# Cross-attention with a spiking feed-forward: Q products of two groups two quarters earlier, the b_o addition in other quarters, 32 dummy matmuls at the first rows

### What is the reference?

```python
# x, ctx: 16 batches x 128 tokens x 256; 16 heads of 16; feed-forward width 1024
Q, K, V = proj(layernorm(x), w_q, b_q), proj(ctx, w_k, b_k), proj(ctx, w_v, b_v)
attn = softmax(einsum('bhsd,bhtd->bhst', Q, K) / sqrt(16))
x = x + (einsum('bhst,bhtd->bhsd', attn, V) merged over heads) @ w_o.T + b_o
h = square(relu(layernorm(x) @ W_fc.T)); y = h @ W_proj.T
# five steps of a leaky integrate-and-fire cell on y, threshold 1, beta 0.9
x = x + (number of spikes) / 5
```

### What was edited?

The Q products of the groups with index 2 and 3 move two quarters forward, with their split and their stacking transfers; the transposes of the normalised x of group 2 move one quarter forward. The b_o addition moves three quarters back for the first two groups and one forward for the others. 32 dummies of 120 columns stand in front of TensorE's wait for the first m_rows transfer.

```diff
-    WARM_UP, WARM = 56, 8
+    WARM_UP, WARM, WARM_ROWS = 56, 8, 32
...
-    LEAD_NORM, LEAD_XT, LEAD_V = [0, -5, -4], [0, -5, -4], [0, 2]
-    LEAD_QK, LEAD_V_C = [[0, 0], [0, 1]], [-2, 2]
+    LEAD_NORM, LEAD_XT, LEAD_V = [0, -5, -4], [0, -5, -3], [0, 2]
+    LEAD_XB = [-3, -3] + [1] * (G - 2)
+    LEAD_QK, LEAD_V_C = [[0, 0, 2, 2], [0, 1]], [-2, 2]
...
-                g = group_at(u, T_XB)
+                g = lead_at(u, T_XB, LEAD_XB)
                 if g is not None:
                     if g == 0:
                         pool.wait_ge(bias_o_done, 1)
...
                     g, k = divmod(n, GB)
+                    if i == 0:
+                        warm(WARM_ROWS)
                     if q == 0:
                         pe.wait_ge(mrow_in, 16 * (n + 1))
```

### What did one profiled run look like?

How to read it: one execution, slowest core, us unless ns; L and a number is a source line. 1 busy time by engine, 2 the same in 40 slices (tenths; PEclk the granted TensorE clock), 3 DMA queues, 4 the chain that set the end, 5 groups by cost and what they waited for, 6 DMA issues and landing times.

```text
span 259.3 us, 6284 instructions
## 1 busy us (share of the span) xinstructions
PE 237.4 (92%) x2388; PEld 221.3 (85%) x2388; DVE 190.5 (73%) x369; ACT 149.8 (58%) x294; POOL 133.6 (52%) x222
## 2 busy tenths in 40 slices
PE   6889999798697999999999999999799899999990
PEld 6889899797597899989998999899798799999980
DVE  5697879899765866589776979697869848653616
ACT  3764757547737676767676666566456465435430
POOL 6416598787882569158935594548335515030000
PEclk9999999999979999999999999999999999999997
DMA  5799337514403240324042403231100010010111
GB/s 178 236 307 247 80 112 196 146 45 121 128 3 104 62 124 3 104 63 126 0 144 63 119 8 90 78 89 36 45 0 4 2 43 0 3 41 0 44 40 40
DMA packets 22410, 21.24 MB, mean 82 GB/s; under 512 B 3046, under 2 KB 22118, under 8 KB 22374
## 3 DMA queue, kind: packets, MB, share of 16 engines
q1 hardware_dynamic: 22329, 20.82, 28.6%
q10 hardware_dynamic: 51, 0.01, 0.0%
HBM read 7.47 MB, written 2.10 MB: 37 GB/s over the span
## 4 chain that ended last, share of the span: by engine, by line
PE 70%; DVE 18%; issue 3%; SPq 3%; DMA 3%; ACT 2%; POOL 1%; POOLq 0%; DVEq 0%; ACTq 0%
PE p_y L941 18%; PE p_mm L830 5%; PE p_g L830 5%; PE p_g L832 5%; PE p_g L831 5%; PE p_mm L831 5%; PE p_mm L832 5%; PE p_s L873 4%; PE p_st L902 4%; DVE row_max L716 3%; DVE qk_rest L758 3%; PE p_t L839 2%; SPq L348 2%; DMA Q<-parts 2%; PE p_o L1052 2%
## 5 line engine op out<-in xcount | busy, mean ns | idle before, releaser
L941 PE MATMUL p_y<-w_proj_raw,h_act 128*128 128x256 f32 x240 | 58.9, 385 | 0.0
L716 DVE TENSOR_REDUCE row_max<-p_s 128x4 f32<-128x512 f32 x52 | 35.6, 685 | 30.0 <-PE p_s L873 27.9
L423 POOL TENSOR_TENSOR prob<-prob 128x512 f16<-128x512 f32 x32 | 38.0, 1186 | 37.7 <-ACT prob L503 37.7
L941 PEld LDWEIGHTS p_y<-w_proj_raw,h_act 128*128 128x128 f32 x240 | 43.3, 191 | 4.5
L503 ACT ACTIVATE prob<-p_st 128x512 f32<-128x512 f32 x64 | 38.1, 595 | 13.0 <-PE p_st L902 9.4
L830 PE MATMUL p_g<-x_hi,w_fc_hi 128*128 128x256 f32 x128 | 39.4, 308 | 0.0
L831 PE MATMUL p_g<-x_lo,w_fc_hi 128*128 128x256 f32 x128 | 36.2, 283 | 0.0
L832 PE MATMUL p_g<-x_hi,w_fc_lo 128*128 128x256 f32 x128 | 36.1, 282 | 0.0
L543 ACT ACTIVATE h_act<-p_g 128x512 f32<-128x512 f32 x32 | 19.0, 595 | 29.1 <-PE p_g L832 29.1
L787 DVE TENSOR_TENSOR prob<-prob 128x512 f16<-128x512 f32 x32 | 27.5, 860 | 0.0
L830 PEld LDWEIGHTS p_g<-x_hi,w_fc_hi 128*128 128x128 f32 x128 | 24.4, 191 | 0.3
(11 more groups left out here) (132 smaller groups left out, 625.4 us busy)
## 6 DMA issues: line engine op xcount, KB each, us to landing
K<-parts SPq DMA_DIRECT2D x42, 128.0 KB, 2.4
Q<-parts SPq DMA_DIRECT2D x42, 128.0 KB, 2.4
ctx_raw<-ctx_t SPq DMA_DIRECT2D x8, 256.0 KB, 2.6
out<-X SPq DMA_DIRECT2D x7, 256.0 KB, 2.1
X<-x SPq DMA_DIRECT2D x1, 1024.0 KB, 8.5
w_fc_raw<-wfc_t SPq DMA_DIRECT2D x1, 1024.0 KB, 9.9
w_proj_raw<-wproj_t SPq DMA_DIRECT2D x1, 1024.0 KB, 8.6
X<-x SPq DMA_DIRECT2D x2, 256.0 KB, 3.8
```

What stands on the lines that cost most here:

```text
L423: nc.gpsimd.tensor_tensor(prob_lo[:, i % PB, :], prob[:, i % PB, :], prob_hi[:, i % PB, :], ALU.subtract).then_inc(plo_pool_done, 1)
L716: nc.vector.tensor_reduce(row_max[:, n % 3, HQ * q:HQ * (q + 1)], scores(i), AX.X, ALU.max).then_inc(max_done, 1)
L941: return nc.tensor.matmul(y_bank(g, k), h_act[:, buf, j, S * k:S * (k + 1)], W_raw["proj"][:, 2 * i + j, :], start=2 * i + j == 0 and (k = ...
```

### How fast was the old version?

| what | before |
|---|---|
| time, median of 2 runs | 263.21 us (262.58 to 263.85) |
| profiled execution: its time / its span | 261.07 us / 259.3 us |
| TensorE matmuls busy | 237.4 us (92%) |
| VectorE / ScalarE / GpSimd busy | 190.5 / 149.8 / 133.6 us |
| chain that ended last | PE 70%, DVE 18%, issue 3%, SyncE's queue 3%, DMA 3% |

### Faster or slower?

The kernel now needs 1.5% more time.

The changed kernel takes 266.38 us (median of 11 runs, 263.90 to 267.66) against 262.72 us (10 runs) before: 3.66 us more, ratio 1.0148 with a 95% interval of 1.0101 to 1.0194. The profiled executions lie 4.83 us apart (265.90 and 261.07 us), since the one of before is at the fast end of its runs; the traces are therefore used for where time goes, the medians for how much.

What follows compares the result with a forecast made beforehand. TensorE's instruction order was taken as the bound (busy 92% of the span); gains of 4.8 us against 2.2 us at the first rows gave −2.6 us, 260.5 us, range 257.8 to 263.2 us.

Steps and rivals of the forecast that it cites:

- Both waits for Q's transfers go, 3.5 us, and the clock stays up, 1.3 us, all on TensorE's path.: First-pass scores, first quarters of third and fourth groups: waits on Q's stacking transfers vanish, −3.5 us; with clock, gains 4.8 us.
- Full clock without the wait, 1.3 us.: After the second Q wait, TensorE ran 4 us at granted clock 0.67; without the wait, full clock saves 1.3 us.
- The first rows come 2.6 us later, at a cost of 2.2 us.: At TensorE's first rows: transposes and 32 dummies delay them to 31.1 us, 0.45 us only moved; cost +2.2 us.
- The b_o additions move with slack on both sides: 0.: On GpSimd: the moved b_o additions have slack on both sides, so they cost 0.
- It ends slower if the K transfers, now last in SyncE's queue, take over the wait for Q.: In SyncE's queue: K transfers, last of twelve, replace the Q wait; start cost and VectorE crowding remain, about 265.5 us.

### Why was the prediction wrong?

The prediction was 260.5 us, 2.6 us less than before; it became 3.7 us more. The main cause: two of the three parts of the change cost time, and the third, which was to pay for them, gained nothing. The 32 dummies (matmuls whose results nobody uses) cost 2.2 us: 262.41 to 264.60 us when they are added to the moved Q products, and 262.87 to 265.09 us when they are added alone. The moved b_o additions cost 1.8 us when they are added last (264.60 to 266.38 us), and putting back that of the second group alone takes all of it away (264.26 us). The move of the Q products alone changed nothing (262.41 against 262.87 us, ratio 0.9992, 0.9958 to 1.0025).

- "Both waits for Q's transfers go, 3.5 us, and the clock stays up, 1.3 us, all on TensorE's path." This step failed. With the Q products moved alone the waits did go, but other waits took their place. Less the half microsecond that the earlier transposes were to cost (the normalised x at 28.91 against 28.44 us), the prediction makes this part about −4.3 us; it measured −0.5 us (262.41 against 262.87 us), within the noise. The error was to count only the waits that end, and not what the moved work had covered. ScalarE's order sets when the exponential of a quarter is done: after a copy of K's product and the normalisation. TensorE's scores of the next quarter wait for that exponential, and the 1.43 us of Q products had filled the time. In quarter 11 of the kernel before (a quarter is four heads of one batch, and all engines walk one list of quarters), TensorE's Q products and ScalarE's work end almost together:

```profile
56.90 0.39 PE L902 MATMUL p_st<-Q,K 99*128 99x128 bf16 x4
...
56.88 0.84 ACT L565 ACTIVATE parts<-p_mm,bias_qk 128x256 bf16<-128x256 f32 x2 [1.09 <-PE p_mm L832]
57.60 1.09 ACT L490 ACTIVATE xn<-X,shift,rstd 128x256 f32<-128x256 f32 x2
58.59 0.59 ACT L503 ACTIVATE prob<-p_st 128x512 f32<-128x512 f32 x1
...
57.32 0.36 PE L830 MATMUL p_y<-xt_hi,w_q_hi 128*128 128x256 f32 x1
...
58.69 0.28 PE L832 MATMUL p_y<-xt_hi,w_q_lo 128*128 128x256 f32 x1
```

In the changed kernel the middle copy of Q's parts, waiting for VectorE, stands in front as well, and TensorE has nothing to do:

```profile
61.42 0.39 PE L905 MATMUL p_st<-Q,K 99*128 99x128 bf16 x4
...
61.69 0.63 ACT L483 ACTIVATE parts<-qk_rest 128x512 bf16<-128x512 f32 x1 [1.38 <-DVE qk_rest L759]
62.23 0.82 ACT L566 ACTIVATE parts<-p_mm,bias_qk 128x256 bf16<-128x256 f32 x2
62.94 1.08 ACT L491 ACTIVATE xn<-X,shift,rstd 128x256 f32<-128x256 f32 x2
63.93 0.59 ACT L504 ACTIVATE prob<-p_st 128x512 f32<-128x512 f32 x1
...
64.66 0.38 PE L905 MATMUL p_st<-Q,K 99*128 99x128 bf16 x4 [1.97 <-ACT prob L504]
```

  That copy makes the wait longer than what was uncovered: from the scores of the quarter to its exponential it is now 2.51 us (61.42 to 63.93) in place of 1.69 us (56.90 to 58.59). This share, about 0.8 us, is read from the trace and has no run of its own. What shows that the quarters were idle is a run with dummies of the length of the Q products in the two quarters that these had left: 2.8 us of added work, and 265.29 us against 266.38 us; of the 1.97 us wait 0.78 us was left. So each set of Q products was paid a second time: it was free where it stood, and cost about 1.4 us in quarters 1 and 9, where the lag of the changed kernel grows by 1.4 and 1.5 us.
- "Full clock without the wait, 1.3 us." This step failed too. The clock fell all the same, only earlier: before, it was 0.67 from 72 to 76 us, behind a 1.98 us wait for Q's transfers; with the Q products moved alone it was 0.50 from 66 to 68 us, behind a 1.97 us wait for the exponential. The Trainium skill's page "TensorE: Matmul & The Clock Gate" (What's actually happening) says that the clock gate follows how busy TensorE has been; the trace agrees as far as both spells come behind a wait of about 2 us, whatever TensorE waited for.
- "The first rows come 2.6 us later, at a cost of 2.2 us." These are the first transposed scores, which wait for the first transfer of m_rows; the dummies stand ahead of them. They came 2.7 us later (31.15 against 28.44 us), so this size was right. Of it the dummies are 1.7 us, and added to the moved Q products they cost the kernel 2.2 us. They gained nothing there: their gain could only have been clock, and the granted clock is 1.00 from 26 to 36 us without them.
- "The b_o additions move with slack on both sides: 0." This step failed, at 1.8 us. Moved alone they cost nothing that can be measured (262.84 against 262.86 us). But in the whole change the addition of the second group now starts 0.05 us ahead of a subtraction on VectorE, which then took 1.81 us, and 0.75 us with the additions back; behind it came the low part of the attention output, and TensorE waited 1.42 us for it, against 0.37 us. In the kernel with the addition alone that lateness lies under the 1.99 us wait for Q's transfers, which the other part takes away. With this one addition put back, the whole change took 264.26 us. The price stood in the trace of the kernel before: a multiplication on VectorE that began 0.27 us behind this same addition, in its old quarter, took 1.30 us, and 0.41 us where no addition ran:

```profile
56.00 1.28 POOL L461 TENSOR_TENSOR X<-X,bias_o 128x512 f32<-128x512 f32 x1
...
56.27 1.30 DVE L804 TENSOR_TENSOR att<-att,inv_sum 128x256 f32<-128x256 f32 x1
...
66.80 0.41 DVE L804 TENSOR_TENSOR att<-att,inv_sum 128x256 f32<-128x256 f32 x1
```

  The Trainium skill's page "SBUF — State Buffer" (SBUF: two separate sides) says that a VectorE operation with two SBUF inputs and a GpSimd operation that reads SBUF hold a shared port pair one after the other and the later one blocks; the trace agrees, with the subtraction ending 0.59 us after the addition's end.
- "It ends slower if the K transfers, now last in SyncE's queue, take over the wait for Q." A wait did stay at the third group's first scores, 0.88 us of the 1.5 us; the profile does not show what ended it. But this is not what made the kernel slow. The kernel with the b_o addition of the second group put back is the same one up to that point, and in its profiled execution the wait is not there, so it comes in some executions and not in others; and that kernel still took 1.4 us more than the kernel before (264.26 against 262.86 us).

What stays open in part is the price of the dummies. Alone they cost 2.2 us, of which only 0.87 us shows at the first rows of the profiled execution. In the four timed runs with a mean granted clock of 0.986 or 0.987 they cost about that: a median of 263.83 us, against 262.95 us for the nine runs of the kernel before at the same clock. The other six had a lower clock, 0.977 to 0.983, and took 264.84 to 266.96 us, so the rest of the price goes with the clock. In the profiled execution a longer wait for Q's transfers at the third group (2.41 in place of 1.5 us) came ahead of a further spell at the lower clock; that the same happened in the other runs is not shown, and no run separates the two. With the Q products moved as well there is less to explain, since the way to the first rows itself grows by 1.67 us of the 2.2 us.

### What carries over to other kernels?

Before work is moved out of a quarter, ask which engine's latency it covers there: on an engine that works in order, work beside another engine's chain is free, and the same work in a full quarter is not. A wait that is taken away uncovers what lay under it, so each part of a change that touches the same stretch has to be priced with the wait gone. And before an addition on GpSimd is moved, look at how long VectorE's operations beside it take in the trace, not only at whether there is slack. Dummies ahead of a wait are worth at most the clock they save; what they are longer than the wait is plain delay.

### What had not been expected of the hardware

A GpSimd addition of 1.27 us made a VectorE subtraction that began 0.05 us later take 1.81 us in place of 0.73 to 0.75 us, and 1.80 us in a second kernel: it was finished only 0.6 us past the addition. And the transfers into Q landed much later when they were issued right behind a large load in the same queue, though no run changed that alone: in the stretch from 26 to 60 us the transfers into Q landed in a median of 2.4 us before, and of 6.5 us in the changed kernel, where they were issued 0.8 us behind the 1 MB load of W_proj (39.18 and 40.01 us) and not 11 us behind it (35.27 and 46.16 us).
